# Attentions 0 and 2 of a gated cross-attention stack reordered, and one mask moved from TensorE to VectorE

## The chip, the cores and the metric

The kernel runs on one core of a Trainium2 chip. The metric is the device time of one execution in microseconds. Lower is better.

## The reference, cut to what matters

Eight layers are computed on x (8 batches, 256 tokens, 256 channels): four cross-attentions to a context and four feed-forward layers, each added to x by a gate. The change touches only attentions 0 and 2, which are softmax attentions over the keys, with 16 heads of 16 channels.

```
x = x + tanh(g_xattn[0]) * attention0(layernorm(x), ctx, mask)      # mask (256 x 256), shared by all batches
x = x + tanh(g_ffn[0])   * ffn0(layernorm(x))
...
x = x + tanh(g_xattn[2]) * attention2(layernorm(x), ctx, pad mask)  # mask (8 x 256), one row per batch
...
# in both attentions, per batch and head:
scores = q @ k.T / 4                       # 256 x 256
scores = where(mask, -inf, scores)
weights = softmax(scores)                  # over the keys
out = (weights @ v, heads side by side) @ Wo (+ bo)
```

## The kernel before, in words

The five engines run their own queues in program order, and every dependence between them is a semaphore written by hand. So the order of the lines in each engine's block is the order of the work.

An attention goes through 8 batches, one per slot (`slot_keys(b)`, written once per engine). f32 precision is kept by splitting queries and keys into three bf16 parts and putting them side by side in "packs" (`Qpack`, `Kpack`, a ring of three): 96 rows, one row for the pad mask, and in the queries two rows for the negated row maximum (high and low part). One matmul per half of the tokens (`t` = 0, 1) then gives a head's scores.

For each batch this happens:

- `proj_k`, `proj_q`, `proj_v` (PE): keys into P1, queries and values into P0, two PSUM banks that the outputs use too.
- `split_k`, `split_q`, `middle_k`, `middle_q` (ScalarE, lines 1446 to 1468) and `rest_k`, `rest_q`, `low_k`, `low_q` (VectorE, lines 1851 to 1864): the three bf16 parts. `rest_k` needs `split_k`, `middle_k` needs `rest_k`, `low_k` needs `middle_k`, and the same for the queries.
- Packs: six DMAs of the keys on POOL's queue behind `low_k` (line 336), six of the queries on SP's behind `low_q` (line 463), in attention 2 one more for the pad mask. SP's `slot_keys` issues first the packs, then the load of a later batch's context (`ctxT`), which waits for `proj_v`, then the row of the maxima.
- `smax(b, h)` (PE, line 855): scores with queries in the partitions, only for the row maxima, into A[2] and A[3] in turn. In attention 0 a second matmul with the identity adds the mask (line 858). `row_max(b, h)` (VectorE, line 1898) reduces the bank. `smax` of a head waits until the maximum of the head two before is taken.
- `max_turn` (PE, line 869), `max_part` (ScalarE, line 1473), `max_rest` (VectorE, line 1903), two DMAs (SP, line 479): the 16 maxima per query become two rows of the query pack. `scores(b, 0)` waits for them.
- `scores(b, h)` (PE, line 884; mask by line 887 in attention 0): keys in the partitions, minus the maximum, into A[0] and A[1] in turn. `exps` (ScalarE, line 1480) follows, and `scores` of a head waits for the exponential of the head two before.
- `values(b, c)` (PE, line 893): four heads weighted. `outputs_out`, `output_turn`, `divide`, `output_back`, `outputs_back`, `output`, `residual` (ScalarE, PE line 924, VectorE 1937 and 1941, PE 932, ScalarE 1521, PE 944, VectorE 1951): division by the sum of the weights, output projection and addition to X.

A slot interleaves the scores of batch b, the maxima of b + 1, the projections of b + 3, the splits and packs of b + 2 and the outputs of b - 1. `proj_k(b)` from b = 4 waits for `residual(b - 3)`, and `proj_q(b)` for `max_rest(b - 1)`, because of the banks P0 and P1. `smax(b, 0)` waits for both packs of batch b.

## Time and profile before

| | us |
|---|---|
| median of 3 runs | 2020.55 |
| lowest and highest | 2018.66, 2020.64 |
| the profiled execution | 2014.52 |
| its span, first to last instruction | 2012.6 |
| mean granted TensorE clock | 0.899 |

The rows further down come from that profiled execution. PE is TensorE's matmuls, DVE VectorE, ACT ScalarE, POOL GpSimd, SPq the issue of DMAs on SyncE. Times in the views of order of time are microseconds from the start of the span. Instructions of one engine overlap: a duration is longer than the distance between two starts when they follow each other closely. Attention 0 takes from about 41 to 280 us (first maximum to last residual), attention 2 from 863 to 1086 us.

### The profile page before, as it was taken

What the parts mean: (1) busy time and instruction counts of PE and PEld (TensorE: products, weight loads), DVE (VectorE), ACT (ScalarE), POOL (GpSimd) and SP (SyncE); (2) the same over time, 40 slices, a digit from 0 to 9 for tenths busy, and PEclk for the clock granted to TensorE, in tenths of its full rate; (3) what the DMA queues carried; (4) which work ended last, traced back from release to release, by engine and by line L of the source; (5) the groups of instructions that cost most, each with busy time, mean ns of one, the idle gap of its engine ahead of it and who ended that gap; (6) DMA issues with size and microseconds to landing.
All of it is one profiled execution on the core that took longest, in us unless ns stands there. A gap on an engine that the chain in (4) does not pass through costs nothing.

```text
span 2012.6 us, 29431 instructions
## 1 busy us (share of the span) xinstructions
PE 1630.8 (81%) x10535; PEld 1228.1 (61%) x10536; DVE 1094.8 (54%) x2157; ACT 835.0 (41%) x1848; POOL 296.8 (15%) x351
## 2 busy tenths in 40 slices
PE   4999972595688874478887999999979863999997
PEld 3677760474455543335554678787745443999997
DVE  5555526513599998756663444535469956222221
ACT  3454430221777652335554622212289941222221
POOL 1101000441212000011110000000022101233332
PEclk8999975797789987679998999999989975999999
DMA  7535233124634224575524100000186534522221
GB/s 147 70 53 69 33 132 146 26 43 99 95 58 69 35 30 150 141 95 75 70 33 168 67 1 1 0 1 1 43 111 97 78 124 179 158 36 36 36 36 27
DMA packets 82713, 144.32 MB, mean 72 GB/s; under 512 B 13802, under 2 KB 68594, under 8 KB 79218
## 3 DMA queue, kind: packets, MB, share of 16 engines
q1 hardware_dynamic: 62626, 102.85, 22.1%
q0 software_dynamic: 19968, 39.87, 12.9%
q8 instruction: 76, 1.25, 0.3%
q14 instruction: 43, 0.35, 0.1%
HBM read 75.63 MB, written 27.79 MB: 51 GB/s over the span
## 4 chain that ended last, share of the span: by engine, by line
PE 59%; DVE 24%; ACT 5%; issue 5%; DMA 5%; SPq 2%; POOL 0%; DVEq 0%; POOLq 0%; ACTq 0%
PE ps L1253 12%; PE ps L1358 7%; PE ps L1369 7%; PE ps L893 4%; PE ps L1240 4%; DVE probs L1995 3%; PE ps L944 3%; DVE mx L1898 3%; PE ps L884 3%; PE ps L1173 2%; PE ps L1163 2%; PE ps L855 2%; ACT pT L1485 2%; PE ps L800 2%; DMA Qpack<-QP 2%
## 5 line engine op out<-in xcount | busy, mean ns | idle before, releaser
L1898 DVE TENSOR_REDUCE mx<-ps 128x2 f32<-128x512 f32 x256 | 169.7, 686 | 147.2 <-PE ps L858 76.2
L336 POOL DMA_DIRECT2D Kpack<-KP x192 | 101.5, 536 | 978.3 <-DVE KP L1860 854.7
L1480 ACT ACTIVATE pT<-ps 128x512 f32<-128x512 f32 x256 | 146.1, 595 | 165.1 <-PE ps L887 91.4
L884 PE MATMUL ps<-Qpack,Kpack 99*128 99x256 bf16 (+1 forms) x768 | 163.8, 283 | 29.8 <-ACT pT L1485 11.1
L855 PE MATMUL ps<-Kpack,Qpack 97*128 97x256 bf16 x512 | 118.3, 292 | 48.6 <-DVE mx L1898 27.6
L1358 PEld LDWEIGHTS ps<-xgT,XNT 128*128 128x128 f32 x1280 | 150.4, 193 | 2.0
L1358 PE MATMUL ps<-xgT,XNT 128*128 128x128 f32 x1280 | 150.5, 276 | 0.0
L1369 PE MATMUL ps<-w,mid 128*128 x640 | 144.6, 379 | 0.0
L1687 ACT ACTIVATE mid<-ps 128x512 f32<-128x512 f32 x80 | 43.4, 595 | 206.8 <-PE ps L1358 201.9
L884 PEld LDWEIGHTS ps<-Qpack,Kpack 99*128 99x128 bf16 (+1 forms) x768 | 67.9, 100 | 98.7 <-ACT pT L1485 37.5
L1369 PEld LDWEIGHTS ps<-w,mid 128*128 128x128 f32 x640 | 118.6, 190 | 14.5
L1485 ACT ACTIVATE pT<-ps,nmax 128x256 f32<-128x256 f32 x256 | 120.3, 554 | 16.9 <-DVE nmax L1908 16.6
L1253 PE MATMUL ps<-partB,h 128*128 128x512 f32 x512 | 119.7, 395 | 1.4 <-ACT xn L1662 1.4
L1253 PE MATMUL ps<-partA,h 128*128 128x512 f32 x512 | 120.0, 395 | 0.0
L893 PE MATMUL ps<-pT,V 128*32 128x256 f32 x1536 | 109.6, 400 | 9.0 <-ACT pT L1480 6.5
L1253 PEld LDWEIGHTS ps<-partB,h 128*128 128x128 f32 x512 | 96.4, 188 | 23.9 <-ACT xn L1662 1.4
L1253 PEld LDWEIGHTS ps<-partA,h 128*128 128x128 f32 x512 | 96.5, 188 | 22.9 <-issue 0.5
L1662 ACT ACTIVATE xn<-ps,sc 128x512 f32<-128x512 f32 x64 | 43.2, 687 | 156.2 <-PE ps L1253 156.2
L1494 ACT ACTIVATE probs<-ps 128x512 f32<-128x512 f32 x128 | 77.9, 625 | 65.1 <-PE ps L976 64.8
L747 PE MATMUL ps<-ident,xn 128*128 128x128 f32 x224 | 44.5, 369 | 71.7 <-DVE xn L1810 62.3
L855 PEld LDWEIGHTS ps<-Kpack,Qpack 97*128 97x128 bf16 x512 | 46.2, 101 | 89.2 <-DVE mx L1898 60.9
L974 PE MATMUL ps<-Qpack,Kpack 96*128 96x256 bf16 x256 | 69.4, 294 | 35.1 <-DVE m L1970 32.0
(302 smaller groups left out, 3306.7 us busy)
## 6 DMA issues: line engine op xcount, KB each, us to landing
Kpack<-KP POOLq DMA_DIRECT2D x192, 128.0 KB, 5.3
Qpack<-QP SPq DMA_DIRECT2D x192, 128.0 KB, 7.0
w<-in_w SPq DMA_DIRECT2D x16, 1024.0 KB, 6.7
ctxT<-in_ctxT SPq DMA_DIRECT2D x32, 256.0 KB, 7.6
h<-h_rows SPq DMA_DIRECT2D x2, 4096.0 KB, 22.2
wd<-in_wd SPq DMA_DIRECT2D x4, 1536.0 KB, 14.7
xn_rows<-xn SPq DMA_DIRECT2D x16, 256.0 KB, 3.6
wu<-in_wu SPq DMA_DIRECT2D x4, 768.0 KB, 11.6
```

The costliest lines, as they stand in the source:

```text
L336: eng.dma_start(Kpack[j][DH * k:DH * (k + 1)].rearrange("d (e f) t -> d e (f t)", f=HALF), KP[par][:, part]).then_inc(done, 16)
L855: mm = pe.matmul(A[2 + h % 2][:, t], Qpack[j][0:MASK_ROW + 1, h, t * P:(t + 1) * P], Kpack[j][0:MASK_ROW + 1, h], start=True, stop=L != 0)
L884: mm = pe.matmul(A[h % ring][:, t], Kpack[par][0:rows, h, t * P:(t + 1) * P], Qpack[par][0:rows, h], start=True, stop=L != 0)
L893: mm = pe.matmul(O[c // 2][r0:r0 + VW, c % 2], V[par][:, t, h], weights[:, t], start=t == 0, stop=t == ST - 1)
L1240: mm = pe.matmul(bank, w_, x_, start=i == 0, stop=i == len(pairs) - 1)
L1253: mm = pe.matmul(bank, as_read(w[:, c, o * P:(o + 1) * P], x16), as_read(part[:, v, c], x16), start=v + c == 0, stop=v == 1 and c == HT - 1)
L1358: mm = pe.matmul(bank[:, f % 4 * P:(f % 4 + 1) * P], w1_tile[k % 2][:, c, f * P:(f + 1) * P], xgT3[k % 2][:, c], start=c == 0, stop=c == K ...
L1369: mm = pe.matmul(ps[5 + 2 * (k % 2)][:, 0], mid3[k % 2][:, c], w2_3[:, ds(e, 1), c].squeeze(1), start=c == 0, stop=c == HT - 1)
L1480: act.activation(pT[h % 8][:], A[h % 2][:], ACT.Exp).then_inc(s["exp_done"], 1)
L1485: e = act.activation(pT[h][:, t], A[h % 4][:, t], ACT.Exp, bias=nmax[:, t, h:h + 1], accum_out=esum[:, t, h:h + 1])
L1494: act.activation(probs[u % PROB_RING][:, 2 * k:2 * k + 2], A[(n_ - 1) % 4][:], ACT.Exp).then_inc(s["sc1_done"], 1)
L1898: dve.tensor_reduce(mx[:, :, h], A[2 + h % 2][:], AX.X, ALU.max).then_inc(s["smax_done"], 1)
```

## The change

In attention 0 the mask of the maxima's scores is no longer added by a matmul. `row_max` of attention 0 becomes two VectorE instructions per head, one per half of the tokens. Each adds the mask (bf16, SBUF) to the scores (PSUM), writes the sums into `S1`, a buffer that nothing reads here, and gives the maximum as its accumulator. The mask of `scores` stays on TensorE.

In attentions 0 and 2 the slot is one loop over 16 heads, `maximum(h + 4)` and then `score(h)`. Maxima run four heads ahead: the first four of batch 1 are taken ahead of slot 0, and the last four steps of a slot take the first four of batch b + 2. `values` of the last four heads, `output_turn`, `output_back`, `output` and the projections are spread over the steps. On ScalarE `split_k` moves from the start of the next slot to behind the exponential of head 12, ahead of `max_part` (now behind head 13); on VectorE `rest_k` moves to step 14 of the slot before, and `max_rest` from the end to step 13.

```diff
--- before.py
+++ after.py
@@ -42,6 +42,7 @@
 SOFTMAX_KEYS = (0, 2)
 PACK_RING, CTX_RING = 3, 4
 PROB_RING, UNITS1, AHEAD1 = 3, B * ST, 3
+MAX_AHEAD = 4
 E0, NG0, F0 = 8, 4, 682
 FT0 = -(-F0 // P)
 FL0 = F0 - (FT0 - 1) * P
@@ -853,9 +854,7 @@
                     wait(pe, s["smax_done"], 16 * m + h - 1)
                     for t in range(ST):
                         mm = pe.matmul(A[2 + h % 2][:, t], Qpack[j][0:MASK_ROW + 1, h, t * P:(t + 1) * P],
-                                       Kpack[j][0:MASK_ROW + 1, h], start=True, stop=L != 0)
-                        if L == 0:
-                            mm = pe.matmul(A[2 + h % 2][:, t], ident_bf[:], mask_bf[:, 0, t], start=False, stop=True)
+                                       Kpack[j][0:MASK_ROW + 1, h], start=True, stop=True)
                     mm.then_inc(s["smax_ps"], 1)
 
                 def max_turn(b):
@@ -1006,8 +1005,10 @@
                 if keys:
                     for h in range(H):
                         smax(0, h)
+                    proj_k(2, 2, 0)
                     max_turn(0)
-                    proj_k(2, 2, 0)
+                    for h in range(MAX_AHEAD):
+                        smax(1, h)
                     proj_q(2)
 
                 def slot_keys(b):
@@ -1018,42 +1019,34 @@
                         scores(b, b % PACK_RING, 0, h)
 
                     def maximum(h):
-                        if nearer:
-                            smax(b + 1, h)
-
-                    maximum(0)
-                    maximum(1)
-                    if before:
-                        values(b - 1, 1 - par, CH - 1)
-                    for h in range(2, 6):
-                        maximum(h)
-                    if before:
-                        output_turn(b - 1)
-                    for h in range(10):
+                        if exists(b + 1 + h // H):
+                            smax(b + 1 + h // H, h % H)
+
+                    for h in range(H):
+                        maximum(h + MAX_AHEAD)
                         score(h)
-                        maximum(h + 6)
-                        if h == 3 and before:
-                            output_back(b - 1)
+                        if h == 1 and before:
+                            values(b - 1, 1 - par, CH - 1)
+                        if h == 4 and before:
+                            output_turn(b - 1)
                         if h == 5:
                             values(b, par, 0)
-                            if before:
-                                output(b - 1)
+                        if h == 6 and before:
+                            output_back(b - 1)
                         if h == 7 and nearer:
                             proj_v(b + 1, (b + 1) % CTX_RING)
-                    values(b, par, 1)
-                    score(10)
-                    if nearer:
-                        max_turn(b + 1)
-                    if later:
-                        proj_k(b + 3, (b + 3) % CTX_RING, (b + 3) // CTX_RING)
-                    score(11)
-                    score(12)
-                    if later:
-                        proj_q(b + 3)
-                    score(13)
-                    values(b, par, 2)
-                    score(14)
-                    score(15)
+                        if h == 8 and before:
+                            output(b - 1)
+                        if h == 9:
+                            values(b, par, 1)
+                        if h == 11 and later:
+                            proj_k(b + 3, (b + 3) % CTX_RING, (b + 3) // CTX_RING)
+                        if h == 11 and nearer:
+                            max_turn(b + 1)
+                        if h == 13:
+                            values(b, par, 2)
+                        if h == 14 and later:
+                            proj_q(b + 3)
 
                 def unit1(u):
 
@@ -1528,27 +1521,30 @@
                     if b == 0:
                         normed_out(n, 1)
                 if keys:
+                    split_k(2, 0, 0)
                     max_part(0)
 
                 def slot_keys(b):
                     before, nearer, later = exists(b - 1), exists(b + 1), exists(b + 2)
                     par = b % 2
-                    if later:
-                        split_k(b + 2, par, 0)
-                    if before:
-                        outputs_out(b - 1, 1)
-                    if later:
-                        split_q(b + 2, par, 0)
-                        middle_k(b + 2, par)
-                        middle_q(b + 2, par)
                     for h in range(H):
                         exps(b, h)
-                        if h == 4 and before:
+                        if h == 0 and later:
+                            split_q(b + 2, par, 0)
+                        if h == 1 and later:
+                            middle_k(b + 2, par)
+                        if h == 2 and before:
+                            outputs_out(b - 1, 1)
+                        if h == 3 and later:
+                            middle_q(b + 2, par)
+                        if h == 7 and before:
                             outputs_back(b - 1)
-                        if h == 10 and nearer:
+                        if h == 11:
+                            outputs_out(b, 0)
+                        if h == 12 and exists(b + 3):
+                            split_k(b + 3, 1 - par, 0)
+                        if h == 13 and nearer:
                             max_part(b + 1)
-                        if h == 12:
-                            outputs_out(b, 0)
 
                 def unit1(u):
                     b, even = u // ST, u % ST == 0
@@ -1895,7 +1891,15 @@
                 def row_max(b, h):
                     m = 8 * m_order[L] + b
                     dve.wait_ge(s["smax_ps"], 16 * m + h + 1)
-                    dve.tensor_reduce(mx[:, :, h], A[2 + h % 2][:], AX.X, ALU.max).then_inc(s["smax_done"], 1)
+                    if L != 0:
+                        dve.tensor_reduce(mx[:, :, h], A[2 + h % 2][:], AX.X, ALU.max).then_inc(s["smax_done"], 1)
+                        return
+                    if b == 0 and h == 0:
+                        dve.wait_ge(s["mask_ready"], 1)
+                    for t in range(ST):
+                        e = dve.tensor_tensor_reduce(S1[:, 2 * (h % 8) + t], A[2 + h % 2][:, t], mask_bf[:, 0, t], 1.0, NEG_EXP,
+                                                     ALU.add, ALU.max, mx[:, t, h:h + 1])
+                    e.then_inc(s["smax_done"], 1)
 
                 def max_rest(b):
                     m = 8 * m_order[L] + b
@@ -2005,30 +2009,34 @@
                 if keys:
                     for h in range(H):
                         row_max(0, h)
+                    rest_k(2, 0)
                     max_rest(0)
+                    for h in range(MAX_AHEAD):
+                        row_max(1, h)
 
                 def slot_keys(b):
                     before, nearer, later = exists(b - 1), exists(b + 1), exists(b + 2)
                     par = b % 2
                     for h in range(H):
-                        if nearer:
-                            row_max(b + 1, h)
+                        ahead = h + MAX_AHEAD
+                        if exists(b + 1 + ahead // H):
+                            row_max(b + 1 + ahead // H, ahead % H)
+                        if h == 1 and later:
+                            rest_q(b + 2, par)
                         if h == 2 and later:
-                            rest_k(b + 2, par)
+                            low_k(b + 2, par)
                         if h == 4 and later:
-                            rest_q(b + 2, par)
-                        if h == 5 and later:
-                            low_k(b + 2, par)
-                        if h == 6 and before:
+                            low_q(b + 2, par)
+                        if h == 5 and before:
                             divide(b - 1)
-                        if h == 7 and later:
-                            low_q(b + 2, par)
-                        if h == 12 and before:
+                        if h == 8 and nearer:
+                            take_values(b + 1, 1 - par)
+                        if h == 10 and before:
                             residual(b - 1)
                         if h == 13 and nearer:
-                            take_values(b + 1, 1 - par)
-                    if nearer:
-                        max_rest(b + 1)
+                            max_rest(b + 1)
+                        if h == 14 and exists(b + 3):
+                            rest_k(b + 3, 1 - par)
 
                 def unit1(u):
                     b, even = u // ST, u % ST == 0
```

## Rows read from the trace of the kernel before

**Rows 1.** The page, part 1: busy us (share of the span) x instructions.

```profile
PE 1630.8 (81%) x10535; PEld 1228.1 (61%) x10536; DVE 1094.8 (54%) x2157; ACT 835.0 (41%) x1848; POOL 296.8 (15%) x351
```

**Rows 2.** Table of stretches, attention 0: from:to, length, busy, PEclk, DMA share, GB/s.

```profile
41.50:85.60 44.10, 39.59 (x296) 27.28 (x299) 25.41 (x41) 16.23 (x31) 3.14 (x6) 0.96 0.62 82
...
114.60:143.60 29.00, 27.86 (x242) 21.24 (x246) 16.24 (x31) 15.09 (x32) 3.14 (x6) 1.00 0.47 65
...
201.50:227.50 26.00, 24.72 (x227) 18.16 (x230) 16.24 (x31) 14.72 (x30) 3.13 (x6) 1.00 0.46 63
227.50:252.70 25.20, 23.81 (x214) 17.32 (x214) 13.60 (x26) 10.92 (x20) 0.00 (x0) 1.00 0.01 2
252.70:279.90 27.20, 21.27 (x184) 13.78 (x184) 4.54 (x13) 12.74 (x22) 0.00 (x0) 0.95 0.00 1
```

**Rows 3.** Table of stretches, attention 2; the last is inside a slot.

```profile
863.00:904.90 41.90, 34.53 (x194) 18.86 (x194) 25.88 (x45) 15.99 (x31) 4.39 (x7) 0.74 0.69 90
904.90:931.00 26.10, 21.73 (x177) 14.37 (x178) 16.49 (x34) 14.70 (x31) 4.62 (x7) 1.00 0.51 72
...
958.20:985.40 27.20, 22.98 (x176) 15.10 (x176) 16.65 (x34) 14.67 (x31) 4.42 (x7) 0.94 0.56 69
...
966.40:971.00 4.60, 4.60 (x32) 2.72 (x31) 2.96 (x5) 1.57 (x3) 2.23 (x3) 0.63 1.08 123
```

**Rows 4.** PE in order of time, slot 2: start, us, instruction, [idle before].

```profile
118.14 0.28 PE L855 MATMUL ps<-Kpack,Qpack 97*128 97x256 bf16 x1 [0.58 <-DVE mx L1898]
118.26 0.28 PE L858 MATMUL ps<-mask_bf,ident_bf 128*128 128x256 bf16 x1
...
125.74 1.09 PE L893 MATMUL ps<-pT,V 128*32 128x256 f32 x16
126.77 1.99 PE L944 MATMUL ps<-wo,OT 128*128 128x256 f32 x8
128.60 0.28 PE L884 MATMUL ps<-Qpack,Kpack 99*128 99x256 bf16 x1
...
130.38 1.89 PE L838 MATMUL ps<-wv,ctxT 128*128 128x256 f32 x8
132.11 0.27 PE L884 MATMUL ps<-Qpack,Kpack 99*128 99x256 bf16 x1
```

**Rows 5.** VectorE in order of time, slots of attention 0 and 2.

```profile
121.56 0.76 DVE L1941 TENSOR_TENSOR Oq<-ps,rden 128x256 f32<-128x256 f32 x2
122.23 0.68 DVE L1898 TENSOR_REDUCE mx<-ps 128x2 f32<-128x512 f32 x1
122.83 0.68 DVE L1864 TENSOR_TENSOR QP<-qr,QP 128x512 bf16<-128x512 f32 x1
...
976.60 0.17 DVE L1892 COPY V<-keep 128x16 f32<-128x16 f32 x1
```

**Rows 6.** ScalarE in order of time: split_k in attention 0, accumulators in attention 3.

```profile
143.22 0.48 ACT L1446 ACTIVATE kf<-ps,bk 128x256 f32<-128x256 f32 x1
143.58 0.49 ACT L1447 ACTIVATE KP<-ps,bk 128x256 bf16<-128x256 f32 x1
...
1502.44 0.50 ACT L1485 ACTIVATE pT<-ps,nmax 128x256 f32<-128x256 f32 x1
...
1502.89 0.51 ACT L1485 ACTIVATE pT<-ps,nmax 128x256 f32<-128x256 f32 x1
```

**Rows 7.** DMA issues of one slot, time to landing of queries and maxima.

```profile
120.77 3.14 POOL L336 DMA_DIRECT2D Kpack<-KP  x6 [25.84 <-DVE KP L1860]
...
123.54 3.82 SPq L463 DMA_DIRECT2D Qpack<-QP  x6
...
136.99 1.20 SPq L479 DMA_DIRECT2D Qpack<-MR  x2
...
DMA to landing us min/median/max: 6.3/7.6/8.5
...
Qpack<-MR SPq DMA_DIRECT2D x2, 8.0 KB, 1.8
```

## Prediction

> **What bounds the kernel now.** I began with the busy line of the page [rows 1]: TensorE (PE) is busy 81% of the span, VectorE (DVE) 54%, ScalarE (ACT) 41%. An average says nothing of the two stages that the change touches, so the second view is the table of stretches, cut where the last four heads of a batch are weighted, once per batch. Attention 0 takes 44.1 us from its first maximum to the end of slot 0, then 29.0 us for each of slots 1 to 4 (one stands for four), 26.0 and 25.2 for slots 5 and 6 and 27.2 for the rest [rows 2]. Attention 2 takes 41.9, then 26.1 and three times 27.2 [rows 3]. The reader is to see two things. In attention 0 PE is busy 27.9 of 29.0 us at a granted clock of 1.00 [rows 2]: PE is the bound. In attention 2 PE is busy 23.0 of 27.2 us, at 0.94, with a stretch of 4.6 us at 0.63 in each slot, behind the part of the slot where PE waits for DVE [rows 3]: there it is the order.
>
> The third view is PE in order of time, for the price of one matmul. A 256-column bf16 matmul costs 0.11 us (118.14 to 118.26), four weighted heads 1.03, the output product 1.83 and any other f32 product 1.73 [rows 4]; that is 0.216 for a pass of 256 columns, so 0.11 for a transposed block of 128: 0.87, 0.43 and 0.22 for the turn of the outputs, the turn back and the turn of the maxima. A slot of attention 0 is then 128 bf16 matmuls 14.2, four weightings 4.1, four products 7.0, turns 1.5: 26.8 us of the 29.0; the other 2.2 are waits, most of them for DVE, as in the first of [rows 4]. Without the 32 mask matmuls of the maxima it is 23.3, and in attention 2, with no mask at all, 19.7.
>
> **The mask moved to VectorE.** It removes 256 matmuls, 28.2 us of PE at 0.11. On DVE one reduction of 512 columns (0.60 from start to start, 122.23 to 122.83) becomes two fused ones of 256 with an accumulator output. The trace has no such instruction. Below, it costs what a 256-column instruction from PSUM costs with no accumulator, 0.335 (two from 121.56 to 122.23) [rows 5]. Above, it costs its whole duration, 0.42 as the second of L1941 has it (0.76 less 0.335), and a small instruction's 0.17 (L1892) for the accumulator, with no overlap. Nearest is ScalarE's 256-column instruction with an accumulator, 0.45 from start to start against 0.36 without [rows 6], so 0.09 more; I take 0.335 + 0.075 = 0.41, that is 0.82 per head, with ends of 0.67 and 1.18. DVE's slot goes from 15.7 (16 x 0.60 and 6.05 of other work) to 19.2, still under PE's 23.3, but the sixteen maxima ahead of slot 0 go at DVE's pace: 0.70 each now, 0.82 after, 1.6 us later with nothing beside them. The writes into S1 cost nothing of their own: nobody waits for them, and nobody reads them.
>
> The Trainium skill, "VectorE: DVE Perf Modes", § The DRAIN you can't avoid, says that a next instruction does not start until the pipe is empty. The rows contradict it, with durations of 0.68 and starts 0.60 apart [rows 5]. By it two instructions with their reads would be the 1.18 per head of the upper end, which is the slower rival below.
>
> **The new order.** I walk one full slot, time 0 at its first maximum, in program order with the prices above. PE's own work reaches head step 12 at 17.9. On the way attention 0 has three waits for DVE. At step 4 a maximum needs the buffer of the head two before, whose row maximum stood behind rest_q and ends at 4.4; PE came at 3.9: 0.6. At step 6 output_back needs divide, which is queued behind the maximum that ends at 8.0 and takes 1.1 with its reciprocals, of which [rows 5] show the second half: 9.2, where PE came at 8.45: 0.75. At step 11 proj_k needs residual of b-1, which frees P1 and stands behind the maximum that ends at 17.5: 18.3, where PE came at 17.6: 0.65. With 0.3 in small gaps PE comes to step 12 at 20.2. The rest of what is moved (values, output_turn, output, outputs_out, outputs_back, take_values, middle_k, middle_q) has its inputs when its turn comes, by the same walk, and is costed at nothing; what covers it are the f32 products of steps 7 and 8, 4.2 us of PE alone. Now the two moved waits.
>
> *Packs.* smax(b+2, 0) moves from the start of the next slot into step 12 of this one. It needs the keys and queries of batch b+2 in their pack. score(0) ends at 0.7, its exponential at 1.5, split_q (four at 0.36 [rows 6]) at 2.9, rest_q 3.6, a row maximum 4.4, low_k 5.1; POOL issues from 5.4. In the trace POOL begins at 120.77, SP at 123.54, the last query DMA is issued 3.2 later and lands after 8.5: 14.5 us from POOL's first issue to all packs in place [rows 7]. So the packs are there at 19.9. PE comes at 20.2: covered by 0.3, where the old order had 8 us and more of cover. In attention 2 PE has less to do and comes at 18.4; its packs, begun at 5.0, carry the row of the pad mask too and a DMA share of 0.56 for 0.47 [rows 2, 3]; I take 15.0, and they land at 20.0: a new wait of 1.6. Behind smax in PE's queue stands all of the rest of the slot, scores and values too. On SP the packs' DMAs stay ahead of ctxT's load, which waits for proj_v (step 7, 12.0) and costs nothing, and ahead of the row of the maxima.
>
> *Row of the maxima.* split_k moves from the slot's start to ACT's step 12, ahead of exp 13 and max_part. From step 12 at 20.2: score 12 in PSUM 21.1, exp 12 21.7, split_k 23.1, exp 13 23.7, max_part 24.0, max_rest 24.4. DVE's next maxima are queued behind max_rest, and proj_q(b+3) at PE's step 14 waits for it; PE was ready at 23.4, a new wait of 1.0. Then 1.73 and the last step 0.67: the slot ends at 26.8. SP's two DMAs of the row are issued 1.2 and land 1.8 later [rows 7]: 24.4 + 0.6 + 1.8 = 26.8, just in time for score(0) of the next slot. In attention 2 the same steps take 6.2 from step 12 on: 26.2.
>
> **The sum**, against the profiled execution's 2014.5 us (span 2012.6); the median of the runs shown is 2020.55, 6.0 above it.
> - Attention 0, ahead of and in slot 0. Maxima done 1.1 later, then split_k, max_part, rest_k, max_rest, four maxima and proj_q: slot 0 starts at 62.1. Its packs begin at 67.3 and land at 82.3 (15.0 again: the share of the first stretch is 0.62 [rows 2]), though PE could be at step 12 at 76. That 6 us wait is the price of four heads ahead in the first slot: slot 1 starts at 88.8 and the weighted heads that now come at 85.6 come at 90.2: 4.6 later. After so long a wait I add 1.5 for lower clock, as the stretch at 0.63 cost in attention 2 [rows 3]: -6.1.
> - Slots 1 to 4: 29.0 - 26.8 = 2.2 each, +8.8.
> - Slot 5 has no proj_k or proj_q; max_turn waits for the last maximum and the packs for 20.4: 25.4 for 26.0, +0.6. Slots 6 and 7: four maxima fewer and output steps spread between scores; from the mark in slot 6 to the last weighting of slot 7 the same walk gives 39.9 for 43.1: +3.2.
> - Attention 2: slot 0 starts at 882.3, packs at 902.5, mark at 909.9 for 904.9, and 1.5 of clock: -6.5. Slots 1 to 4: 107.7 now, 4 x 26.2 after, +2.9. The rest as in attention 0 with shorter steps, +1.9. Together -1.7.
> In all 6.5 - 1.7 = 4.8 us saved: 2009.7 for the profiled execution, **2015.7** for the median. The 28 us taken off PE mostly go into waits: the slot is no longer PE's.
>
> **Rivals.**
> (a) The packs are not late. The 14.5 us of transfers were measured with ctxT's load behind them and with nothing pressing; if they land 2 to 3 us sooner, slot 0 loses 3 less in each attention, attention 2's full slots are 25.0 for 26.2 (4.8), and with the clock at 1.00 in both first slots (3) and the small waits halved (3) it is 17 less: 1999. For: in the trace ctxT's load stands right behind the queries, and after the change it must wait for proj_v first. Against: the DMA share inside the burst is 1.08 [rows 3], so its length is that of its bytes, and those stay.
> (b) Slower: the fused maximum does not overlap, 1.18 per head. Place: every row_max of attention 0. The sixteen ahead of slot 0 cost 5.8 more than at 0.82. In a full slot DVE has 24.9 us of its own work, and the maxima ahead of low_k, divide and residual each come 0.36 later per head, so that the walk gives 29.4 for 26.8 (10.4 over four); slots 5 to 7 lose 3. That is 19.2 more: 2035. It decides from about 0.92 per head, where the 4.8 saved are used up.
> (c) The pieces cancel: waits of the new order as above, but the clock falls in full slots of attention 2 as now or in attention 0 too, 1 us a slot over half of them: 2020, with a spread of 4. Also here: that the reordering does not do what it says, as each queue meets the same next wait.
>
> **Numbers.** The forecast's case 0.40 (2009 to 2022), (a) 0.22, (b) 0.20, (c) 0.18. What a measurement can tell from no change here is about 0.2%, 4 us. Faster: two thirds of the first case and (a), 0.49. Same: 0.13 of the first and 0.10 of (c), 0.23. Slower: (b) and the rest of (c), 0.28. Range: 1996 leaves out the deep end of (a), 2037 the end of (b), where more than the maxima is late, some 0.13 together.
>
> **What would show each step.** In the changed profile: L858's matmuls gone; the new maximum in two instructions of 0.40 to 0.45 with starts 0.41 apart (0.57 says (b)); PE's wait at the maxima's first head put down to a Qpack or Kpack DMA, 6 us in slot 0 of each attention, about 1.6 in full slots of attention 2 and near none in attention 0; proj_q released by DVE's MR; distances between equal steps of 26.8 and 26.2. No wait for packs in slot 0 makes the forecast wrong by (a); distances over 28 in attention 0 make it wrong by (b).

## The result, and the profile after

| | before | after |
|---|---|---|
| median (20 runs each), us | 2020.05 | 2016.65 |
| lowest and highest | 2017.06, 2024.16 | 2007.74, 2020.70 |
| the profiled execution | 2014.52 | 2017.07 |
| its span | 2012.6 | 2015.1 |

The ratio is 0.9983, with a 95% interval of 0.9975 to 0.9991. The change saves 3.4 us, where 4.8 were forecast. The profiled executions lie the other way round (2.5 us longer after). A single execution can't show a difference of 3 us over the whole span, so the stages are compared here, and the verdicts on the total use the timed runs.

The page of the kernel after, part 1, answers to [rows 1]:

```profile
PE 1615.6 (80%) x10279; PEld 1209.7 (60%) x10280; DVE 1107.6 (55%) x2541; ACT 830.2 (41%) x1848; POOL 296.7 (15%) x351
```

The 256 matmuls are gone, but PE's busy time fell by 15.2 us only, not by the 28.2 that they cost at 0.11 us each. Matmuls elsewhere have become slower, and the mean granted clock of the execution is 0.890 for 0.899. The table of stretches shows where; it answers to [rows 2] and [rows 3], cut at the same places: to the mark of slot 0, then one full slot, the longest full slot, and the same for attention 2, then the last one before the last mark of attention 2.

```profile
39.80:93.10 53.30, 42.35 (x240) 25.43 (x241) 31.81 (x158) 17.34 (x36) 3.14 (x6) 0.76 0.52 67
93.10:119.60 26.50, 24.61 (x207) 17.94 (x206) 17.54 (x79) 14.50 (x32) 3.13 (x6) 1.00 0.51 71
119.60:147.70 28.10, 24.83 (x208) 17.94 (x207) 17.73 (x79) 14.55 (x32) 3.14 (x6) 1.00 0.47 67
861.99:909.30 47.31, 35.00 (x204) 19.11 (x204) 28.73 (x50) 16.97 (x36) 4.39 (x7) 0.83 0.61 77
909.30:934.90 25.60, 21.55 (x175) 14.57 (x174) 16.82 (x35) 14.26 (x32) 4.62 (x7) 1.00 0.51 73
...
959.70:986.10 26.40, 21.66 (x176) 14.56 (x174) 16.84 (x35) 14.29 (x31) 4.42 (x7) 1.00 0.58 71
...
1056.50:1074.80 18.30, 15.87 (x115) 8.48 (x112) 2.63 (x7) 9.91 (x19) 1.27 (x1) 0.75 0.00 1
```

Full slots are shorter in both attentions, with PE waiting inside them (24.6 busy of 26.5, 21.6 of 25.6). Both first stretches are much longer. The first one has 240 matmuls for 296 and yet more busy time, 42.4 for 39.6: the granted clock fell from 0.96 to 0.76.

PE in order of time, the kernel after, gives the new waits: those for the packs in slot 0 of either attention and in attention 2's full slots, and the four waits of one slot of attention 0 that do not concern the packs. Columns: start, duration, engine, line, tiles, idle before and its releaser.

```profile
83.20 0.61 PE L856 MATMUL ps<-Kpack,Qpack 97*128 97x256 bf16 x2 [4.16 <-DMA Qpack<-QP]
...
122.66 0.39 PE L856 MATMUL ps<-Kpack,Qpack 97*128 97x256 bf16 x2 [0.38 <-DVE mx L1900]
...
136.08 1.97 PE L801 MATMUL ps<-ctxT,wk 128*128 128x256 f32 x8 [0.51 <-DVE X L1955]
...
142.22 1.99 PE L819 MATMUL ps<-XNT,wq 128*128 128x256 f32 x8 [0.83 <-DVE MR L1907]
...
146.48 0.28 PE L883 MATMUL ps<-Qpack,Kpack 99*128 99x256 bf16 x1 [1.38 <-DMA Qpack<-MR]
...
901.67 0.41 PE L856 MATMUL ps<-Kpack,Qpack 97*128 97x256 bf16 x2 [4.90 <-DMA Kpack<-pad_rows]
927.53 0.39 PE L856 MATMUL ps<-Kpack,Qpack 97*128 97x256 bf16 x2 [0.71 <-DMA Kpack<-pad_rows]
...
978.72 0.39 PE L856 MATMUL ps<-Kpack,Qpack 97*128 97x256 bf16 x2 [1.49 <-DMA Kpack<-pad_rows]
```

The slot of 28.1 us is one of four like the 26.5 one; what sets it apart is the last of its waits, 1.38 us for the row of the maxima.

VectorE in order of time, the kernel after, has the new instruction, which answers to [rows 5]:

```profile
57.48 0.40 DVE L1900 CUSTOM_DVE_ANT_0 S<-ps,mask_bf 128x256 bf16<-128x256 f32 x1
57.82 0.07 DVE L1900 DVE_READ_ACCUMULATOR2_ANT mx<- 128x1 f32 x1
57.82 0.41 DVE L1900 CUSTOM_DVE_ANT_0 S<-ps,mask_bf 128x256 bf16<-128x256 f32 x1
58.17 0.07 DVE L1900 DVE_READ_ACCUMULATOR2_ANT mx<- 128x1 f32 x1
58.17 0.41 DVE L1900 CUSTOM_DVE_ANT_0 S<-ps,mask_bf 128x256 bf16<-128x256 f32 x1
```

It starts every 0.345 us, so a head costs 0.69. The accumulator is read by an instruction of its own, 0.07 long, which starts together with the next maximum and adds next to nothing to the pitch (0.335 for a plain instruction of that size [rows 5]).

The comparisons below go by three measures of each kernel's trace: the distances between marks (the weighting of the last four heads of the batch before, as in [rows 2] and [rows 3], the first one from the first maximum), and a stage's length, from the first maximum to the start of the last residual.

| kernel | attention 0: first, slots 1 to 4, 5 to 7 | length | attention 2: first, slots 1 to 4, 5 to 7 | length | ratio |
|---|---|---|---|---|---|
| before | 43.9; 29.0 x 4; 26.0, 25.3, 17.9 | 237.5 | 41.6; 26.1, 27.2 x 3; 24.5, 21.7, 16.1 | 221.3 | 1 |
| after | 53.3; 26.5, 28.1, 26.8, 26.5; 25.7, 22.9, 17.6 | 236.0 | 47.3; 25.6, 24.8, 26.4, 24.9; 24.4, 21.4, 18.2 | 223.1 | 0.9983 |
| e1 mask only | 45.2; 27.7, 28.0, 28.7, 27.6; 24.7, 23.4, 17.9 | 232.9 | 43.7; 26.1, 26.1, 27.3, 27.3; 24.5, 21.7, 16.0 | 222.6 | 0.9973 |
| e2 order only | 50.0; 28.3, 29.4, 28.3, 28.3; 26.1, 24.7, 16.5 | 240.5 | 47.2; 25.7, 25.0, 26.3, 24.8; 24.3, 21.4, 16.7 | 220.7 | 1.0036 |
| e3 split_k late | 53.3; 25.4, 25.4, 25.7, 25.4; 24.6, 23.9, 16.5 | 227.9 | 49.5; 24.3, 23.3, 24.9, 23.3; 23.8, 21.4, 18.0 | 218.5 | 0.9909 |
| e4 first slot | 50.4; 26.5, 28.2, 26.6, 26.5; 25.7, 22.9, 17.6 | 233.0 | 45.8; 25.7, 24.9, 26.5, 24.9; 22.9, 21.2, 14.7 | 214.5 | 0.9947 |
| e5 prologue mask | 51.0; 26.5, 26.5, 27.1, 26.5; 24.6, 23.5, 17.5 | 230.9 | 50.3; 26.9, 25.4, 26.8, 24.8; 24.0, 21.0, 17.3 | 224.1 | 0.9975 |
| e6 attention 0 only | 52.3; 26.5, 27.8, 26.8, 26.5; 24.6, 23.0, 17.8 | 234.4 | 43.3; 26.1, 26.1, 27.3, 27.3; 24.5, 21.7, 16.0 | 222.1 | 0.9974 |
| e7 split_q first | 52.1; 26.0, 27.1, 26.0, 26.0; 24.1, 23.9, 16.5 | 229.3 | 51.6; 25.4, 24.9, 26.3, 24.7; 23.8, 21.9, 17.2 | 223.5 | 0.9958 |
| e8 = e3 + e4 | 50.6; 25.4, 25.4, 25.6, 25.4; 24.6, 23.9, 16.5 | 225.1 | 48.4; 24.2, 23.5, 24.9, 23.5; 24.0, 21.3, 15.8 | 213.3 | 0.9913 |
| e9 = e3 + e6 | 52.0; 25.4, 25.4, 25.7, 25.4; 24.9, 23.0, 16.5 | 227.4 | 42.3; 26.1, 27.2, 27.3, 27.3; 24.5, 21.7, 16.1 | 222.2 | 0.9946 |
| e10 = e3 + e7 | 53.9; 24.9, 24.9, 25.1, 24.9; 24.1, 23.1, 17.8 | 228.0 | 51.6; 23.9, 23.3, 24.9, 23.2; 23.2, 21.4, 14.7 | 214.0 | 0.9911 |
| e11 = e3 + e4 + e7 | 46.8; 24.7, 24.9, 25.1, 24.9; 25.5, 23.3, 17.7 | 220.5 | 47.0; 23.4, 23.4, 25.0, 23.3; 23.6, 21.0, 17.3 | 211.6 | 0.9871 |

The reader is to see that full slots repeat (slots 1 and 4 of attention 0 are 26.5 in after, e4, e5 and e6), and that first and last stretches do not: attention 2's last distance is 18.2 after and 14.7 in e4, with the same code. A first stretch of the new order also has more work in it: its mark stands behind four more heads' maxima and two more heads' scores than the mark of the old order, in attention 0 16 matmuls or 1.8 us at 0.11 without the mask's matmuls of the maxima, and 24 or 2.6 us with them. That work is moved and comes off the stretches at the end.

### The profile page after: what moved, and what is told of

It is laid out like the page before. It is cut to its first block, busy times and chain, and to the rows that moved or that the text cites. A ratio compares the mean times of both kernels' runs of the same rounds, so it can differ in the third digit from the quotient of the medians.

```text
span 2015.1 us, 29304 instructions
## 1 busy us (share of the span) xinstructions
PE 1615.6 (80%) x10279; PEld 1209.7 (60%) x10280; DVE 1107.6 (55%) x2541; ACT 830.2 (41%) x1848; POOL 296.7 (15%) x351
## 3 DMA queue, kind: packets, MB, share of 16 engines
q1 hardware_dynamic: 62626, 102.85, 21.9%
## 4 chain that ended last, share of the span: by engine, by line
PE 55%; DVE 23%; DMA 8%; ACT 7%; issue 5%; SPq 3%; POOL 0%; DVEq 0%; POOLq 0%; ACTq 0%
PE ps L1246 12%; PE ps L1351 7%; PE ps L1362 7%; PE ps L1233 4%; DVE probs L1999 3%; DMA Qpack<-QP 3%; PE ps L943 2%; DMA Kpack<-pad_rows 2%; PE ps L1166 2%; PE ps L1156 2%; PE ps L892 2%; PE ps L883 2%; PE ps L819 2%; ACT pT L1478 2%; SPq L464 2%
## 5 line engine op out<-in xcount | busy, mean ns | idle before, releaser
L1473 ACT ACTIVATE pT<-ps 128x512 f32<-128x512 f32 x256 | 151.8, 607 | 194.8 <-PE ps L886 102.1
L883 PE MATMUL ps<-Qpack,Kpack 99*128 99x256 bf16 (+1 forms) x768 | 169.8, 288 | 31.7 <-ACT pT L1478 11.5
L856 PE MATMUL ps<-Kpack,Qpack 97*128 97x256 bf16 x512 | 108.2, 298 | 49.9 <-DMA Kpack<-pad_rows 19.2
L1900 DVE CUSTOM_DVE_ANT_0 S<-ps,mask_bf 128x256 bf16<-128x256 f32 x256 | 95.2, 420 | 57.9 <-PE ps L856 57.8
L892 PE MATMUL ps<-pT,V 128*32 128x256 f32 x1536 | 113.7, 412 | 4.0 <-ACT pT L1473 1.7
L1895 DVE TENSOR_REDUCE mx<-ps 128x2 f32<-128x512 f32 x128 | 84.7, 686 | 53.5 <-PE ps L856 52.4
L1246 PEld LDWEIGHTS ps<-partB,h 128*128 128x128 f32 x512 | 96.2, 188 | 24.3 <-ACT xn L1658 1.5
L1246 PEld LDWEIGHTS ps<-partA,h 128*128 128x128 f32 x512 | 96.3, 188 | 23.3 <-issue 0.5
L1658 ACT ACTIVATE xn<-ps,sc 128x512 f32<-128x512 f32 x64 | 43.3, 687 | 156.7 <-PE ps L1246 156.6
## 6 DMA issues: line engine op xcount, KB each, us to landing
wd<-in_wd SPq DMA_DIRECT2D x4, 1536.0 KB, 15.2
```

Source lines behind the costliest of these rows:

```text
L856: mm = pe.matmul(A[2 + h % 2][:, t], Qpack[j][0:MASK_ROW + 1, h, t * P:(t + 1) * P], Kpack[j][0:MASK_ROW + 1, h], start=True, stop=True)
L883: mm = pe.matmul(A[h % ring][:, t], Kpack[par][0:rows, h, t * P:(t + 1) * P], Qpack[par][0:rows, h], start=True, stop=L != 0)
L892: mm = pe.matmul(O[c // 2][r0:r0 + VW, c % 2], V[par][:, t, h], weights[:, t], start=t == 0, stop=t == ST - 1)
L1246: mm = pe.matmul(bank, as_read(w[:, c, o * P:(o + 1) * P], x16), as_read(part[:, v, c], x16), start=v + c == 0, stop=v == 1 and c == HT - 1)
L1473: act.activation(pT[h % 8][:], A[h % 2][:], ACT.Exp).then_inc(s["exp_done"], 1)
L1895: dve.tensor_reduce(mx[:, :, h], A[2 + h % 2][:], AX.X, ALU.max).then_inc(s["smax_done"], 1)
```

## The experiments

Intervals are 95%, and ratios are to the kernel before on the same chip.

### e1 and e2: each half alone

e1 keeps the old order everywhere and moves the mask of the maxima to VectorE:

```diff
 # before.py, smax; row_max becomes that of after.py
-                                       Kpack[j][0:MASK_ROW + 1, h], start=True, stop=L != 0)
-                        if L == 0:
-                            mm = pe.matmul(A[2 + h % 2][:, t], ident_bf[:], mask_bf[:, 0, t], start=False, stop=True)
+                                       Kpack[j][0:MASK_ROW + 1, h], start=True, stop=True)
```

> The order of before in both attentions; only attention 0's mask of the maxima's scores moves into VectorE's instruction (two of 0.345 us per head, as the changed kernel's trace has them). Theory (the moved waits decide): TensorE's 3.6 us per slot come free, but the first seven us of a slot are already at VectorE's pace there, as in attention 2, whose slot of the old order is 27.2 us with no mask at all; so a full slot of attention 0 goes from 29.0 to about 27.6, packs are never waited for, and the whole is 6 us faster than before, ratio 0.997. Rival (TensorE's work decides): 25 us of matmuls in the slots gone are 25 us gained, slot 25.4, ratio 0.988. Second rival (the mask matmuls kept the clock up): slots as in the theory, but the stretch from the first maximum to the end of slot 0 gets longer than 44.1 us by 3 or more at a clock under 0.90, ratio 0.999.

e2 is the changed kernel with these lines and `row_max` put back, so that only the order is new:

```diff
 # after.py, smax; row_max becomes that of before.py
+                                       Kpack[j][0:MASK_ROW + 1, h], start=True, stop=L != 0)
+                        if L == 0:
+                            mm = pe.matmul(A[2 + h % 2][:, t], ident_bf[:], mask_bf[:, 0, t], start=False, stop=True)
-                                       Kpack[j][0:MASK_ROW + 1, h], start=True, stop=True)
```

> The new order in both attentions; attention 0's mask of the maxima's scores stays on TensorE, with one reduction of 512 columns per head. Theory: a full slot of attention 0 is then 26.8 us of matmuls plus the two or so of waits for VectorE and the row of the maxima, 29.0 to 29.5 where before has 29.0 and the changed kernel 26.5; the first slot still waits for its packs, but only some 2 us as TensorE comes later. Attention 2 as in the changed kernel, 1.8 us slower than before. Whole: 2 to 6 us slower than before, ratio 1.002. Rival (the order itself is what pays and the mask is free on TensorE while it waits): slots near 27, ratio 0.998 as the changed kernel.

Measured: e1 2013.57 us, 0.9973 [0.9963, 0.9984]; e2 2026.62 us, 1.0036 [1.0023, 1.0050]. So the mask alone gains 5.5 us, and the order alone costs 7.3. The kernel with both lies between, and is better than the sum of the two: a full slot of attention 0 is 1.0 us shorter on average with the mask alone, 0.4 with the order alone and 2.0 with both.

The mask takes 32 x 0.11 = 3.5 us off PE in each slot of attention 0, and e1's slots are only 0.3 to 1.4 us shorter. PE's waits over slots 1 to 4 (85 to 202 us; engine, line, waited for, us in total, times, longest) of e1:

```profile
PE ps L855 <- DVE mx L1902: 10.7, 15, 0.9
PE ps L891 <- ACT pT L1478: 1.4, 5, 0.3
```

and of before:

```profile
PE ps L855 <- DVE mx L1898: 4.6, 12, 0.6
```

So 6.1 of the 14 us went into waits for VectorE, whose head costs 0.09 more, and 1.4 into waits for the exponentials. Another 3 are busy time at a lower clock: it is 0.94 in slots 2 and 3 of e1, for 1.00, and PE is busy 26.1 us in slot 2, where slot 1 at 1.00 has the same 207 matmuls in 24.7.

```profile
40.20:85.40 45.20, 38.46 (x224) 22.48 (x224) 27.66 (x139) 16.03 (x31) 3.14 (x6) 0.75 0.61 79
85.40:113.10 27.70, 24.67 (x207) 17.75 (x207) 17.25 (x80) 14.94 (x31) 3.14 (x6) 1.00 0.50 68
113.10:141.10 28.00, 26.13 (x207) 18.75 (x207) 17.30 (x79) 15.01 (x31) 3.14 (x6) 0.94 0.48 67
```

In the first stretch the second rival is half right. The clock falls to 0.75, for 0.96 before, but in the old order that costs little: 45.2 for 43.9. The lower clock is not a matter of one execution: over the whole kernel it is 0.886 to 0.892 in e1's eight runs (0.889 on average), and 0.893 to 0.899 (0.897) in the thirteen of the kernel before beside them. In e2's six, with the mask's matmuls kept, it is 0.891 to 0.900 (0.895).

The first stretch of e2 and its first maximum of batch 2:

```profile
40.08:90.10 50.02, 43.27 (x320) 29.87 (x322) 29.49 (x47) 17.67 (x36) 3.15 (x6) 0.94 0.55 72
...
81.10 0.28 PE L856 MATMUL ps<-Kpack,Qpack 97*128 97x256 bf16 x1 [2.45 <-DMA Qpack<-QP]
```

It is 6.1 longer than before, at nearly the clock of before: 2.6 are the work moved ahead of the mark, and 2.45 the wait for the first slot's packs. Its attention 2 has a full slot of 25.5 on average, as after, with a first stretch of 47.2. The total lost more than the 2 to 6 us expected, while the full slots were shorter than expected (28.3, 29.4, 28.3, 28.3 for 29.0 to 29.5). The profiled execution is the fastest of e2's six (2018.76 for a median of 2026.62), so the traces do not show where the rest of the 7.3 lies.

### e3: split_k behind max_part

```diff
@@ ScalarE, slot_keys @@
-                        if h == 12 and exists(b + 3):
-                            split_k(b + 3, 1 - par, 0)
                         if h == 13 and nearer:
                             max_part(b + 1)
+                        if h == 13 and exists(b + 3):
+                            split_k(b + 3, 1 - par, 0)
```

> The changed kernel with one line moved: in the slots of both attentions ScalarE does split_k(b+3) behind max_part instead of ahead of exp 13. Theory: max_part, max_rest and so proj_q come 1.4 us sooner; proj_q's wait (0.8 to 1.3 us) goes and so does the wait of score 0 for the row of the maxima, the slots that are not held by packs become 1 us shorter, the others too since what stands behind the packs' wait gets shorter: 1.0 x 10 slots, 8 to 10 us faster than the changed kernel, 2007, ratio to before 0.9940. Rival (packs hold every slot, as the transfers have their own time): below 3 us, ratio 0.998. Worse if rest_k gets late instead: rest_k then waits for split_k about 0.5 us with the next maxima behind it.

Measured: 2002.92 us, 0.9909 [0.9893, 0.9925], a larger gain than the 0.9940 expected. PE's waits over slots 1 to 4 of attention 0 (85 to 202 us) of the kernel after:

```profile
PE ps L819 <- DVE MR L1907: 3.3, 4, 0.8
PE ps L801 <- DVE X L1955: 2.0, 4, 0.5
PE ps L856 <- DVE mx L1900: 1.5, 4, 0.4
PE ps L883 <- DMA Qpack<-MR: 1.4, 1, 1.4
PE ps L931 <- DVE Oq L1945: 0.7, 4, 0.2
```

and of e3 (93.3 to 202 us):

```profile
PE ps L801 <- DVE X L1955: 2.0, 4, 0.5
PE ps L856 <- DVE mx L1900: 1.9, 5, 0.4
PE ps L931 <- DVE Oq L1945: 0.7, 4, 0.2
```

Both waits for the row of the maxima are gone, of `proj_q` (3.3) and of `scores` (1.4), and nothing took their place: slots of 25.4 for 26.5 to 28.1. In attention 2 the four slots take 95.8 for 101.7. Moving one evacuation behind a short copy is worth 15 us by the ratios (0.9983 less 0.9909), four times the change itself; the two stages' lengths of one execution each show 12.7 of it.

### e4: the first slot's packs get two more steps

Slot 0 asks for the first maxima of batch 2 two at a time in steps 14 and 15 rather than one each in steps 12 to 15; VectorE the same.

```diff
@@ TensorE, slot_keys @@
-                        maximum(h + MAX_AHEAD)
+                        if b > 0 or h < H - MAX_AHEAD:
+                            maximum(h + MAX_AHEAD)
+                        elif h >= H - 2:
+                            maximum(H + 2 * (h - (H - 2)))
+                            maximum(H + 2 * (h - (H - 2)) + 1)
```

> The changed kernel, but slot 0 of both attentions takes the first four maxima of batch 2 two at a time in steps 14 and 15 instead of one at a time from step 12. Theory: TensorE reaches these two or three us later, and so waits 1 to 2 us for batch 2's packs instead of 4.2 (attention 0) and about 5 (attention 2); part comes back as VectorE is behind at the start of slot 1. 2 to 3 us gained in each attention, 4 to 6 in all, 2012, ratio to before 0.9960; the granted clock behind slot 0's wait stays at its upper level. Rival (the packs' landing sets the start of slot 1 in any case): under 1 us, ratio 0.998.

Measured: 2007.90 us, 0.9947 [0.9934, 0.9960]. PE in order of time, e4, at the first maximum of batch 2 of each attention:

```profile
83.99 1.04 PE L856 MATMUL ps<-Kpack,Qpack 97*128 97x256 bf16 x4 [2.24 <-DMA Qpack<-QP]
...
899.28 0.75 PE L856 MATMUL ps<-Kpack,Qpack 97*128 97x256 bf16 x4 [3.28 <-DMA Kpack<-pad_rows]
```

for 4.16 and 4.90, and the first stretches are 2.9 and 1.5 us shorter. The wait costs what stands behind it in PE's queue. The clock was expected to stay at its upper level behind the wait and did not: from 82 to 93 us it is 0.84, where the kernel after has 0.69. Of the 8.6 us by which this execution's attention 2 is shorter, 3.5 are not of the edit: its last distance is 14.7 at a clock of 1.00 for 18.2 at 0.75.

```profile
1051.60:1066.40 14.80, 12.10 (x115) 6.73 (x113) 2.62 (x7) 10.04 (x19) 1.28 (x1) 1.00 0.01 2
```

### e5: the mask of the maxima ahead of slot 0 back on TensorE

```diff
@@ smax; row_max takes the plain reduction for b == 0 @@
-                                       Kpack[j][0:MASK_ROW + 1, h], start=True, stop=True)
+                                       Kpack[j][0:MASK_ROW + 1, h], start=True, stop=L != 0 or b > 0)
+                        if L == 0 and b == 0:
+                            mm = pe.matmul(A[2 + h % 2][:, t], ident_bf[:], mask_bf[:, 0, t], start=False, stop=True)
```

> Edit: the changed kernel, but the sixteen maxima of batch 0 of attention 0 (those ahead of slot 0, with nothing beside them) have their mask added by TensorE again, with VectorE's plain reduction; the other seven batches keep the fused maximum. Theory: the first stretch (first maximum to the mark of slot 0, 53.3 us at a granted clock of 0.76) lost 3.3 us more than the new order alone costs (50.0 at 0.94), because TensorE without the mask's matmuls is idle for most of the maxima and its clock stays at the lower level in the f32 products behind them. Then the clock of the first stretch comes back to 0.93 or more, the stretch to 50 to 50.5, all other stretches stay, and the time is 3 us below the changed kernel's: ratio to the kernel before 0.9968. Rival: the fused maximum's own pace (0.69 against 0.60 per head) sets the stretch and the clock follows other work: TensorE has then only 16 x 0.1 us to win, the clock stays near 0.76 and the stretch at 52 or more; ratio 0.998.

Measured: 2016.71 us, 0.9975 [0.9962, 0.9989]. The table of stretches over the maxima ahead of slot 0 and the products behind them, first the kernel before:

```profile
39.80:53.00 13.20, 10.32 (x60) 5.33 (x60) 9.19 (x15) 0.00 (x0) 0.00 (x0) 0.80 1.10 153
53.00:62.00 9.00, 7.19 (x42) 5.09 (x42) 4.81 (x9) 3.96 (x10) 0.00 (x0) 1.00 0.04 11
```

then the kernel after:

```profile
39.80:53.00 13.20, 11.09 (x37) 3.85 (x38) 11.76 (x64) 0.00 (x0) 0.00 (x0) 0.50 0.96 127
53.00:62.00 9.00, 6.24 (x22) 4.29 (x21) 3.85 (x18) 3.08 (x6) 0.00 (x0) 0.69 0.01 2
```

then e5:

```profile
39.80:53.00 13.20, 11.19 (x60) 5.68 (x60) 9.33 (x14) 0.00 (x0) 0.00 (x0) 0.71 1.05 151
53.00:62.00 9.00, 5.90 (x36) 4.53 (x36) 5.13 (x21) 3.08 (x6) 0.00 (x0) 1.00 0.02 3
...
82.00:93.00 11.00, 10.91 (x76) 6.94 (x76) 5.50 (x26) 5.53 (x14) 0.00 (x0) 0.71 0.01 3
```

PE in order of time has `proj_k` behind the maxima, first in the kernel after and then in e5:

```profile
51.21 3.62 PE L801 MATMUL ps<-ctxT,wk 128*128 128x256 f32 x8
```

```profile
53.51 1.89 PE L801 MATMUL ps<-ctxT,wk 128*128 128x256 f32 x8
```

Without the mask's matmuls the clock stays at the lower level (0.50, 1.2 GHz) through all the maxima, and `proj_k` takes 3.62 us; with them it rises to 1.00, and `proj_k` takes 1.89. That is the theory, and the first stretch comes back from 53.3 to 51.0. The rival, VectorE's pace, is not the cause: `proj_k` starts 11.4 us after the first maximum in the kernel after and 12.5 in e5, so the fused maxima are through sooner, and the time is lost behind them. The stretch does not come back to 50.0 to 50.5, since the clock fell behind the wait for the packs (0.71 from 82 us on, 0.69 in the kernel after), which it had not done in e2. From the packs to the mark it is 9.9 us in both kernels and 9.0 in e2, so all of the 2.3 lies ahead of the packs. The whole stretch is at 0.87, not at the 0.93 expected. In the total, 2 to 3 us could not be told from nothing: the interval holds 0.9983 and 0.9968 alike.

### e6 and e9: attention 2 in its old order

Both keep the change in attention 0 and give attention 2 its old `slot_keys` and prologue; e9 has the edit of e3 besides.

```diff
@@ each engine, after the new slot_keys @@
+                def slot_keys_old(b):
+                    ...                                    # that of before.py
+                if L == 2:
+                    slot_keys = slot_keys_old
```

> Edit: the changed kernel with attention 2 in its old order; attention 0 as changed. Theory: in attention 2, which has no mask to take away, the new order gains 1.0 to 1.5 us in each full slot (25.4 against 26.8 us) and gives all of it and more back in the first slot (47.3 against 41.6), by 1.8 us net. Then attention 2 spans 221.3 us from first maximum to last residual as in the kernel before, for 223.1, attention 0 236 us as changed, and the time is 1.8 us below the changed kernel's: ratio 0.9974. Rival: the stretches of single executions scatter by that much, and attention 2's new order is worth something over many executions: then the ratio is 0.9983 or above.

> Edit: the changed kernel with split_k behind max_part in ScalarE's queue (as e3), but attention 2 in its old order. Theory: with the wait for the row of the maxima gone, the new order pays in attention 2 too: its full slots took 24.0 us in e3 (24.3, 23.3, 24.9, 23.3) against 26.8 in the old order, 11 us over four, less 6 to 8 for the first slot; from first maximum to last residual 218.5 against 222. So this kernel is 3 to 4 us slower than e3: ratio 0.9925. Rival: the first slot's wait for packs gives all of it back over many executions, as it does without the edit: ratio 0.9905.

Measured: e6 2015.49 us, 0.9974 [0.9962, 0.9985]; e9 2008.36 us, 0.9946 [0.9933, 0.9960]. In the kernel as changed, attention 2's new order is worth nothing (0.9983 with it, 0.9974 without; 223.1 and 222.1 us of length). With `split_k` out of the way it is worth 7 us by the ratios (0.9909 with it, 0.9946 without) and 3.7 by the lengths (218.5 and 222.2). e9 was expected at 0.9925; the 4 us beyond it are in no stage of its trace and stay open.

### e7: the packs begun sooner

```diff
@@ ScalarE, slot_keys @@
                     for h in range(H):
-                        exps(b, h)
                         if h == 0 and later:
                             split_q(b + 2, par, 0)
+                        exps(b, h)
```

> Edit: the changed kernel, but in each slot of attentions 0 and 2 ScalarE evacuates the queries of batch b+2 ahead of exp 0, not behind it, so that their packs are begun some 0.8 us sooner. Theory: the packs' landing ends slot 0 of both attentions (4.2 us of wait) and four full slots of attention 2 (1.5 us each), so these six give up to 0.8 us each, 4 to 5 in all; in attention 0's slots 1 to 4 the packs are covered, and exp 0, now 1.4 us later, makes the third score wait: +0.5 each, +2. Together 2 to 3 us below the changed kernel's: ratio 0.9970. Rival: behind the packs TensorE meets the next wait at once (the row of the maxima, VectorE's residual), so that only the costs show: ratio 0.9995, attention 2's slots at 25.4 as they are.

Measured: 2014.00 us, 0.9958 [0.9943, 0.9973]. The total is 5 us below the changed kernel by the ratios, where 2 to 3 were expected: that is within the noise of what the theory gave, but not for its reasons. Attention 0's slots, which should have lost 0.5 each, gained 0.5 each (26.0 for 26.5). VectorE in order of time, the kernel after:

```profile
121.22 0.69 DVE L1852 TENSOR_TENSOR qr<-qf,QP 128x512 f32<-128x512 f32 x1 [1.12 <-ACT QP L1452]
121.83 0.42 DVE L1900 CUSTOM_DVE_ANT_0 S<-ps,mask_bf 128x256 bf16<-128x256 f32 x1
```

and e7:

```profile
120.21 0.69 DVE L1852 TENSOR_TENSOR qr<-qf,QP 128x512 f32<-128x512 f32 x1 [0.45 <-ACT QP L1452]
120.82 0.42 DVE L1900 CUSTOM_DVE_ANT_0 S<-ps,mask_bf 128x256 bf16<-128x256 f32 x1
```

VectorE stood idle before `rest_q` with a row maximum queued behind it, and PE's 0.38 at 122.66 hung on that maximum. The queries evacuated sooner shorten that idle time, PE's wait is gone from e7's full slots of attention 0, and this is their gain. The pack wait itself fell only in attention 2's slot 0 (3.09 for 4.90); in attention 0 it is 4.29 for 4.16, and in full slots 0.56 and 1.44 for 0.71 and 1.49.

### e8, e10 and e11: the edits together

> Edit: the changed kernel with the two edits that each gained: split_k behind max_part in ScalarE's queue (e3), and slot 0 taking the first four maxima of batch 2 in its last two steps (e4). Theory: they act on different waits, the row of the maxima in full slots and the packs in first slots, so their gains add: 13.7 and 8.7 us from the changed kernel's 2016.3, that is 1993 to 1995, ratio 0.9875; slots 1 to 4 of attention 0 at 25.4 and the first stretch at 50.5. Rival: they share a path, since e4's two double steps stand where e3 also acts, and the second gives at most half: 1999, ratio 0.990.

> Edit: the changed kernel with split_k behind max_part (e3) and split_q ahead of exp 0 (e7). Theory: e3 takes away TensorE's wait for the row of the maxima (0.8 and 1.3 us a slot) and e7 its wait for a row maximum that stood behind rest_q (0.4 a slot); two different waits of one slot, so slots 1 to 4 of attention 0 come from 25.4 to 24.9 and the gains add: 2.5 to 4 us below e3, ratio 0.9893. Rival: what e7 gains at the head of the slot is spent in waiting for VectorE's residual at its step 11, which stands in both: slots stay at 25.4, ratio 0.9909.

> Edit: the changed kernel with all three edits: split_k behind max_part, split_q ahead of exp 0, and slot 0 taking the first four maxima of batch 2 in its last two steps. Theory: the third takes 3 us off each first stretch, whatever the full slots do; so ratio 0.9870, 4 to 5 us below e10, at first stretches near 50 and 47 us. Rival, from e8, where the third edit brought nothing measurable on top of split_k: same as e10, 0.9893.

The edits are those of e3 with e4, of e3 with e7, and all three. Measured: e8 2002.41 us, 0.9913 [0.9895, 0.9931]; e10 2002.38 us, 0.9911 [0.9896, 0.9926]; e11 1991.83 us, 0.9871 [0.9856, 0.9886]. e11 is the best kernel of the study, 27 us (1.3%) under the kernel before (2018.81 less 1991.83) and, by the ratios, some 23 under the changed one.

e8 and e10 each add an edit to e3 and come out at e3's ratio, where 0.9875 and 0.9893 were expected. With intervals of 3 to 4 us on either side, a gain of that size over e3 could be missed in e10; e8's interval leaves the full gain out. The rivals did no better as mechanisms: e8's still gave the added edit half of its gain, and e10's had full slots stay at 25.4. The traces show the added edit at work (a first stretch of 50.6 for 53.3 in e8, full slots of 24.9 for 25.4 in e10). In attention 0 the stretches of e10 say what gave it back: slots 1 to 6 gain 3.4 us over e3, and the first distance, the last one and what stands behind it lose 0.6, 1.3 and 1.6. In attention 2 the first one is 2.1 longer, at a clock of 0.69. The first stretch of each attention of e10:

```profile
40.26:94.20 53.94, 43.87 (x244) 26.47 (x248) 31.93 (x160) 18.01 (x37) 3.14 (x6) 0.72 0.51 66
...
857.21:908.80 51.59, 41.56 (x205) 23.11 (x205) 29.13 (x50) 17.40 (x36) 4.40 (x7) 0.69 0.56 70
```

and of e11:

```profile
41.20:88.00 46.80, 36.81 (x242) 22.57 (x242) 31.54 (x158) 17.91 (x38) 3.14 (x6) 0.86 0.58 77
...
847.00:894.00 47.00, 39.08 (x204) 21.91 (x204) 28.90 (x50) 17.43 (x37) 4.39 (x7) 0.72 0.61 77
```

The count of matmuls in attention 0's is nearly the same; PE is busy 43.9 us at 0.72 and 36.8 at 0.86. So e11 is 7.1 us shorter there, not the 3 expected. The same edit alone took 2.9 off in e4, with the stretch at a clock of 0.77 for 0.76, so the rest goes with the clock. In attention 2 the stretch is 4.6 us shorter. Why e4's edit is worth 8 us on top of e10 and nothing on top of e3 is not settled: each difference has 4 to 5 us of noise, and no run held the clock and changed the edit.

## Why the prediction was right, and where its terms were not

The forecast of 2015.7 us is 1 us from the median of 2016.65, and the mechanism is the one that it put first. Its terms were less good than its sum: the first stretch of attention 0 lost 3.3 us more than forecast and the full slots of attention 2 gained 3.1 more, and that such misses cancel to 1 us is luck. In the order of the prediction, from the profiled executions:

- **PE is no longer the bound.** As told: of the 28 us taken off PE most went into waits and clock. e1 shows it without the new order.
- **The fused maximum, 0.82 per head: measured 0.69,** near its lower end of 0.67. The accumulator's 0.075 per instruction was the part that was wrong. Rival (b), which needed 0.92, falls. The prediction gave one half of what the Trainium skill, "VectorE: DVE Perf Modes", § The DRAIN you can't avoid, says: the same paragraph goes on that a next instruction which is not held starts earlier. The trace agrees with that half: an instruction of 0.41 is followed after 0.345. The Trainium skill, "VectorE: DVE Perf Modes", § Two Vector instructions with no wait between them, counts an output of the accumulator as two instructions, and the rows show two.
- **Packs late in slot 0.** As told in kind, and rival (a) falls. Packs were forecast 15.0 us after POOL's first issue; they took 15.4 (67.83 to 83.20). PE waited 4.16 and 4.90 us for them, where 6 were forecast; in attention 0 it came to this point 39.3 us after the first maximum, for the 34.5 forecast. e4 shows that the wait is a cost.
- **Attention 0 to its first mark, -6.1: measured -9.4. This is the step that failed.** The prediction had the maxima cost 1.1 us more and everything else ahead of slot 0 at full clock. Slot 0's first score came 23.0 us after the first maximum (39.78 to 62.75), where 20.6 were forecast (41.5 to 62.1), since the products behind the maxima ran at a clock of 0.50, and of 0.69 from 53 to 62 us. From the packs to the mark it was 9.9 for the 9.4 forecast. e2, with the mask's matmuls kept and the clock at 0.94, loses 6.1 in the stretch; e5 brings back 2.3 of the other 3.3 by the clock ahead of the packs, and the last 1.0 lies behind them, where e2's clock did not fall. The prediction looked for a fall of the clock behind the wait only, not where matmuls were taken away.
- **Slots 1 to 4 of attention 0, 26.8 each, +8.8: measured 26.5, 28.1, 26.8, 26.5, +8.1.** Near by waits of the size forecast: DVE's residual 0.51 (0.65), the row maximum 0.38 (0.6), divide 0.17 (0.75), `proj_q` behind MR 0.83 (1.0), the packs none in these slots. The row of the maxima, "just in time" for the next slot, was late once, by 1.38; that is the slot of 28.1. e3 shows that both last waits came from `split_k` ahead of the maxima, as the walk had it. The prediction saw this wait and its cause, and did not see that it was the largest thing to gain.
- **Slots 5 to 7, +3.8: measured +0.3 and +2.7.** The walk had a wait of `max_turn` for the last maximum, and it is there (1.89 us in slots 5 and 6). It had the row of the maxima at nothing, and that costs 0.66 and 1.81 at the ends of these slots.
- **Attention 2, first slot -6.5: -5.7. Slots 1 to 4, +2.9: +6.0. The rest, +1.9: -2.1.** Together -1.8 for -1.7, which is luck. The slots were 25.4 on average, not 26.2, since only every second one waited for its packs (0.71 and 1.49, not 1.6 in each), and the clock was 1.00. The last stretch ran at 0.75 for the 1.00 of before and took 18.2 us where e4 and e10 took 14.7 at 1.00 with the same code: a loss of one execution, of the kind that rival (c) held ready.
- **The sum:** +4.8 forecast, -0.3 by the stages of one execution each (459.1 for 458.8), 3.4 by 20 runs each.

## What to carry to other kernels

Price a reordering by its first slot as well as by its full ones: running four heads ahead gained 1.5 us a slot in attention 2 (about 1 of it a clock of 1.00 for 0.94) and gave it back where the pipeline fills, where packs begun in slot 0 were asked for in slot 0. In an in-order queue, find the short instruction that others wait for (here `max_part`) and let nothing long stand ahead of it: that one line was worth 15 us, against the 3 of the whole change. And matmuls taken from a thinly filled stretch are not free time: look up the granted clock there before you count them as a gain.

## What was not expected of the hardware

- **Fewer matmuls, slower matmuls.** Ahead of slot 0, the granted clock was 0.80 with 60 matmuls in 13.2 us and 0.50 with 37, and the f32 product behind them took 1.89 us (e5) and 3.62 us (after). The Trainium skill, "TensorE: Matmul & The Clock Gate", § Part 1: The HAM clock gate, says that the gate goes by how busy PE has lately been, and the trace agrees as far as it can tell: e5 differs from the kernel after in that stretch by the mask's matmuls, and by VectorE's plain maxima, alone.
- **The same code at another clock.** Attention 2's last stretch took 18.2 us at 0.75 and 14.7 at 1.00, and the first stretch of attention 2 in the new order, with the same edits in that stretch, 47.3 at 0.83 and 50.3 at 0.78 in e5. e1's first stretch of attention 2, in the kernel before's own code, took 43.7 for 41.6. Differences of 3 us in one stretch of one execution carry no verdict here.
- **The accumulator costs next to nothing on VectorE's pitch.** 0.345 us per 256 columns from PSUM with a mask added, a maximum taken and the sums written, against 0.335 for a plain instruction of that size [rows 5].
